# All shared chunks of a mixture-of-experts layer behind its expert tiles

### What does this kernel compute?

```python
x = x + _layernorm(L0_attn(_layernorm(x)))
x = x + _layernorm(L0_ffn(_layernorm(x)))          # 8 experts, all computed
x = x + _layernorm(L1_attn(_layernorm(x)))         # causal, 4 x 1024 tokens, 16 heads
x = x + _layernorm(L1_ffn(_layernorm(x)))

# L1_ffn: E = 16, K = 4, H = 128, I = 176, NS = 2
topk_idx, topk_w = _gate(x, gate_w, gate_bias)
y = sum over the 4 chosen experts e of w_e * (silu(x @ gate_e.T) * (x @ up_e.T)) @ down_e.T
y = y + silu(x @ shared_gate_w.T) * (x @ shared_up_w.T) @ shared_down_w.T
```

### What was edited?

All eight shared chunks run behind the expert tiles. Chunk 0 joins the chunks that add their result to the gathered sum (`SHARED_LAST`); chunk 7 keeps the other order. The load of the expert down weights is issued ahead of the first row tile's load instead of at the first shared chunk. The expert tiles take over the waits that the first shared chunk had. Apart from this, the normalisations N of chunks 6 and 7 at the start of the last attention layer are placed 14 instead of 4 units of the model behind their statistics.

```diff
-SHARED = ((0, 1), (1, CHUNKS))
-SHARED_LAST = range(1, CHUNKS - 1)
+SHARED_LAST = range(CHUNKS - 1)
...
-        add(("N", a, c), (("Q", a, c, 3) if a != 2 else ("Y3", 0, c, 3), 4), *([(("P1", pa, pc), 0)] if prev else []))
+        add(("N", a, c), (("Q", a, c, 3) if a != 2 else ("Y3", 0, c, 3), 14 if a == 2 and c >= CHUNKS - 2 else 4), *([(("P1", pa, pc), 0)] if prev else []))
...
-        for n, (c0, c1) in enumerate(((0, CHUNKS),) if m == 0 else SHARED):
-            for i in range(NT[m] * c0 - LOOK, NT[m] * c1):
+        for n, (c0, c1) in enumerate(((0, CHUNKS),) if m == 0 else ((0, 0), (0, CHUNKS))):
+            for i in range(NT[m] * c0 - LOOK, NT[m] * c1) if c1 > c0 else ():
...
             if m and n == 0:
-                until([(("Y0", 1, c1 - 1), 0)])
...
-                if kind == "up" and step[1:] == (1, 0):
-                    sp.wait_ge(summed, TB.runs[-1][5])
-                    sp.dma_start(DOWN, t_in["de"]).then_inc(down_in, 16)
                 if kind == "T0":
                     j, (p, n) = step[1], share(step[1])
+                    if j == 0:
+                        sp.wait_ge(summed, TB.runs[-1][5])
+                        sp.dma_start(DOWN, t_in["de"]).then_inc(down_in, 16)
...
                 if k == 1:
                     if j == 0:
-                        pe.wait_ge(gated, NT[1] * SHARED[0][1])
-                        pe.wait_ge(y_copied[1], SHARED[0][1])
+                        pe.wait_ge(e_in[1], 16 * len(experts1))
+                        pe.wait_ge(exped, PHASES[1][1])
+                        pe.wait_ge(evicted, len(TB.runs))
```

More of the change, by code:

```diff
@@ L1043, in up_product @@
                 else:
-                    if i == NT[1] * SHARED[1][0]:
+                    if i == 0:
                         pe.wait_ge(xt_copied, SHARE_AT[-1])
@@ L1059, in down_product @@
                         pe.wait_ge(y_copied[m], c - 1)
-                    if m and c == SHARED[1][0]:
+                    if m and c == 0:
                         pe.wait_ge(ht_copied, SHARE_AT[-1])
```

### Where does the old version spend its time?

The page is one execution under the profiler, slowest core; times in us unless marked ns, Lnnn a source line. Parts: engine busy times, 40 slices in busy tenths (PEclk is TensorE's granted clock), DMA queues, the critical chain, the costliest instruction groups (busy, mean ns, idle before and its releaser), DMA issues.

```text
span 2038.5 us, 34536 instructions
## 1 busy us (share of the span) xinstructions
PE 1747.3 (86%) x11590; PEld 642.7 (32%) x11590; DVE 915.5 (45%) x3060; ACT 1486.3 (73%) x1735; POOL 568.4 (28%) x683
## 2 busy tenths in 40 slices
PE   4898988889888888888899898698888788998991
PEld 1222222222212212222244343223222256656640
DVE  4244343233301101020267777546757467465377
ACT  3999999999999999999744444698878634433420
POOL 2231222221200010000002323343463733656074
PEclk9999999999999999999999999799999899999995
DMA  4534445453321010100001312333324133344222
GB/s 104 179 118 156 136 155 163 135 189 113 125 55 28 25 32 25 32 25 24 1 0 49 121 42 83 105 105 95 105 79 163 49 100 92 113 114 119 70 56 63
DMA packets 145237, 180.69 MB, mean 89 GB/s; under 512 B 18972, under 2 KB 118684, under 8 KB 139164
## 3 DMA queue, kind: packets, MB, share of 16 engines
q1 hardware_dynamic: 130771, 116.93, 19.8%
q0 software_dynamic: 14240, 60.84, 8.4%
HBM read 79.27 MB, written 98.44 MB: 87 GB/s over the span
## 4 chain that ended last, share of the span: by engine, by line
PE 39%; ACT 24%; issue 14%; DVE 12%; POOL 8%; DMA 1%; SPq 0%; DVEq 0%; ACTq 0%; POOLq 0%
ACT PR L834 24%; PE PS L1028 10%; PE PS L1093 5%; PE PS L1042 5%; PE PS L1070 5%; PE PS L1008 4%; POOL expert_rows L778 3%; PE PS L1110 3%; POOL PR L789 2%; PE PS L948 2%; POOL WT L789 2%; PE PS L1158 2%; PE PS L1100 1%; DVE PR L1676 1%; POOL PR L769 1%
## 5 line engine op out<-in xcount | busy, mean ns | idle before, releaser
L834 ACT ACTIVATE PR<-PS 128x1536 f32<-128x1536 f32 (+1 forms) x972 | 1195.6, 1402 | 90.5 <-PE PS L1008 89.5
L1028 PE MATMUL PS<-PR,VG 128*32 128x512 f32 (+3 forms) x5632 | 713.5, 586 | 41.4 <-POOL PR L769 27.2
L1008 PE MATMUL PS<-QG,KG 32*128 32x512 bf16 (+4 forms) x2816 | 374.6, 375 | 125.0 <-ACT PR L834 105.1
L1008 PEld LDWEIGHTS PS<-QG,KG 32*128 32x128 bf16 (+1 forms) x2816 | 95.0, 92 | 664.8 <-ACT PR L834 542.1
L1325 DVE COPY OSB<-PS 128x512 f32<-128x512 f32 x32 | 22.1, 691 | 436.6 <-PE PS L1028 436.6
L1028 PEld LDWEIGHTS PS<-PR,VG 128*32 128x32 f32 x5632 | 118.2, 109 | 228.8 <-issue 185.0
L725 POOL MEMSET VG<- 128x1024 f32 x37 | 35.2, 951 | 516.0 <-PE PS L1028 516.0
L1070 PE MATMUL PS<-PR,MW 128*128 128x512 f32 x304 | 158.7, 605 | 17.9 <-DVE PR L1676 14.7
L901 ACT ACTIVATE PR<-PS,b 128x512 f32<-128x512 f32 x128 | 87.5, 686 | 115.5 <-PE PS L1042 115.5
L778 POOL DMA_INDIRECT expert_rows<-WT,IDX x128 | 126.1, 985 | 103.5 <-DVE IDX L1417 68.2
L750 POOL TENSOR_TENSOR SQ<-QKF 128x512 bf16<-128x512 f32 (+1 forms) x22 | 29.7, 1351 | 446.4 <-issue 216.4
(11 more groups left out here) (218 smaller groups left out, 1853.1 us busy)
## 6 DMA issues: line engine op xcount, KB each, us to landing
expert_rows<-WT POOLq DMA_DIRECT2D x42, 1024.0 KB, 5.7
KG<-k_rows SPq DMA_DIRECT2D x64, 256.0 KB, 3.2
KG<-k_rows SPq DMA_DIRECT2D x32, 512.0 KB, 3.8
KG<-expert_rows SPq DMA_DIRECT2D x158, 64.0 KB
expert_rows<-KG SPq DMA_DIRECT2D x158, 64.0 KB
QG<-q_rows SPq DMA_DIRECT2D x64, 128.0 KB, 3.5
QG<-q_rows SPq DMA_DIRECT2D x32, 256.0 KB, 5.2
q_rows<-PT SPq DMA_DIRECT2D x16, 192.0 KB, 2.8
```

Source lines behind the costliest of these rows:

```text
L834: act.activation(PR[:, at:at + n, :], PS[:, bank:bank + n, :], ACT.Exp, scale=LAYERS[a].scale).then_inc(exped, 1)
L1008: last = pe.matmul(PS[:, slot(e) + n, col:col + CHUNK - off], KG[k][r0:r0 + rows, h // L.hps, kt * P:(kt + 1) * P], QG[k][r0:r0 + rows, h ...
L1028: last = pe.matmul(PS[32 * h:32 * h + 32, ACC, off:CHUNK], VG[:, v, kt, h, :], PR[:, (TB.at[u] + h) % RINGS[a], col:col + CHUNK - off], st ...
```

### How fast was the old version?

| what | value |
|---|---|
| median of three executions | 2046.29 us |
| lowest and highest | 2036.63 and 2046.67 us |
| the profiled execution's own time | 2040.28 us |
| its span | 2038.5 us |
| TensorE matmul busy | 1747.3 us (86%) |
| ScalarE busy | 1486.3 us (73%) |
| VectorE busy | 915.5 us (45%) |
| GpSimd busy | 568.4 us (28%) |

### What happened to the run time?

Slower: a run takes 0.63% more time than it did.

The changed kernel takes 2056.35 us (2052.14 to 2063.73, six executions), the kernel before 2045.03 us in the same comparison (2036.63 to 2046.67, six). The ratio is 1.0063 with a 95% interval from 1.0045 to 1.0081: slower by 0.63%.

The account below looks back on a forecast made before the run. Limits: a weights-and-rows transfer behind attention, then the expert tiles, then gathers and VectorE at the end. 2046.3 + 1 (clock) + 5 (tail) - 1 (tiles) - 4 (later normalisations) gave about 2047 us, range 2034 to 2060.

Parts of the forecast that it names:

- within 0.5%: Whole kernel: the time stays within 0.5% of the kernel before; chance 0.60.
- the case to which 0.23 was given: Whole kernel: slower by over 0.5%; chance 0.23.
- a way to the slow side: Tail and expert tiles: all 9 us of VectorE work queue behind the last gather, routing between tiles costs 5 more; about 2060.
- the tail's 5 us: Behind the expert tiles: the moved chunk brings VectorE about 9 us of work, of which 5 us are lost.
- 1 us gained: Expert tiles: taking the first chunk's normalisation out of them may give back 1 us.
- 1 us lost to a lower clock: First expert tiles: they may run at the lower clock for a while, an estimated 1 us lost.
- Nothing gained at the start: Behind the last attention layer: row tiles still queue behind the expert weights, so removing the chunk there gains nothing.
- the forecast 1641: Start of the expert tiles: first tile expected at the same time as before, about 1641 us, TensorE idle ahead of it.
- The two later normalisations gain 4 us: Last attention layer: exponentials run ahead on ScalarE, removing the first wait and some 2 us of the second; 4 us gained.
- about half may fit into waits: Tail: about half of the roughly 9 us of moved VectorE work fits into its waits, leaving 5 us lost.

### Why was the prediction right and where it was wrong?

The prediction was 2047 us, no change, with a range from 2034 to 2060, and "within 0.5%" as the likeliest outcome. The time, 2056.35 us, lies in the range; the ratio of 1.0063 lies just beyond that bound, in the case to which 0.23 was given. The upper end of the range stood for a way to the slow side that the prediction described: the moved VectorE work queues up behind the last gather, and routing work that ran beside the first shared chunk falls between the expert tiles. The runs show both. So the mechanism was named, but as the less likely case. In the sum itself two terms were wrong: the tail's 5 us were 10.0, and the expert tiles, at 1 us gained and 1 us lost to a lower clock, took 6.5 us more.

**Nothing gained at the start: right.** The prediction said that the first expert tile cannot start earlier relative to the attention layer, because its rows queue behind the 1,408 KB of expert weights, which wait for the last attention product (the weights' load is issued 1.56 us ahead of the rows' in the kernel before). In the changed kernel the rows landed 10.38 us after their issue (10.82 before), and TensorE waited 12.1 us for them (2.1 before). The first tile came at 1635.9 us and not at the forecast 1641, since the attention layer ended earlier. The Trainium skill, page "DMA: Bandwidth & Descriptors", section "Queues, rings and completion order", says that each DMA engine consumes the descriptors of a ring in order; the trace agrees, with rows of 64 KB that take 10.38 us behind the weights. The 1 us of lower clock that was set down for the first tiles was not isolated by a run; the granted clock was 0.78 in their first ten microseconds, and 0.83 before.

**The two later normalisations gain 4 us: right.** The wait of 2.13 us is gone and that of 6.45 us is down to 2.98. Put alone into the kernel before, this part made it 5.9 us faster, ratio 0.9971 [0.9961, 0.9981]. In the profiles the row loads came 2.9 us sooner after the start of the last attention layer with this part alone, and 3.9 us sooner in the changed kernel.

**The tail, 5 us lost: too small, and its mechanism only half right.** The prediction took 9 us of moved VectorE work and let half of it vanish in waits. The tail grew by 10.0 us, from 103.7 to 113.7. The step that failed is "about half may fit into waits": the list is fixed at build time, and a wait takes only what stands at that place in it. In the changed kernel 22 instead of 13 parts of normalisations stand behind the last weighing of gathered rows, and VectorE waits 2.20 and 1.26 us for gathers ahead of them. From the last weighing to the end are 17.5 to 17.6 us with 13 parts, in four kernels, and 27.5 to 27.8 us with 22 parts, in four others. With chunk 0's normalisation left out, 4.5 us of VectorE work, the tail stayed at 113.6 us. With nine parts moved earlier in the list, and no work taken away, the last 17.5 us were as before and the tail fell to 108.9. It did not fall to 103.7, since VectorE then came to the last weighing 3.0 us later behind the last gather, and the last gather itself ended 2.5 us later, which no row puts down to VectorE. So the place in the list explains the 10.0 us, and another place gives back about half of them. The Trainium skill, page "TensorE: Matmul & The Clock Gate", section "Architectural detail: the array is 16× 32×32, not 1× 128×128", says that VectorE's queue is a strict first-in-first-out one; the trace agrees, with 2.20 us waited for a gather while independent normalisations stood behind.

**The expert tiles, 1 us gained: wrong.** They took 6.5 us more. Taking a normalisation out of them was priced; what else had run beside the first shared chunk was left out of the sum. It is the routing of the second share. In the changed kernel VectorE stood 13.02 us for the first tile before it went on with it, so the step that came 7.6 us behind the issue of the row loads came 13.7 us behind it, and the last scatter 154.7 instead of 147.6 us. The tiles came to the end of the first share about as long after the row loads as before (148.6 and 146.6 us). There SyncE waited for the last scatter ahead of the first row load of the second share, the stores behind it in SyncE's list waited too, and ScalarE and then TensorE stood for 5.4 and 4.4 us, followed by ten microseconds at 0.66 of the clock. With 8 scatters left out the tile stretch of the changed kernel fell by 9.4 us, and that of the kernel before by 2.6. This is the prediction's own way to the slow side, "as much as 5 us more" from routing between the tiles, but by a path that it did not name, the late scatters. That the scatters' lateness costs this time is shown by the run without 8 of them; that the routing's new place makes them late is read from the lists and the trace.

**The main cause** of the slower kernel is the move of shared chunk 0. Its work made nine more parts of normalisations stand behind VectorE's last weighing, which lengthened the tail by 10.0 us. And the chunk had filled a wait for a transfer that stayed, with routing beside it; without it the routing and the scatters came later, and the expert tiles waited for them (6.5 us). In the profiles the row loads came 4.6 us earlier against this, 3.9 us of it within the last attention layer, where the later normalisations act.

### What carries over to other kernels?

Work that fills the wait for a transfer is free where it stands. Before moving it, look for what else its steps carry, here the routing that a later wait hangs on. With static lists, do not count an engine's idle time as room: look at which entries stand behind the last event that comes from outside, here the last gather, since those come on top at the end. And a load that waits, in a list which also holds stores, stops the producers of those stores.

### What did the runs show of the hardware?

A stall of 5.4 us on ScalarE went with some 7 to 9 us in the tiles: TensorE came out of it with a granted clock of 0.66 in the next ten microseconds and did 34 matmuls instead of 56. Most scatters and gathers of 128 rows on GpSimd are busy 0.95 to 0.98 us and stand 0.30 us behind the one before; single ones take up to 1.8 us. The 32 of the fourth batch are 40.5 us. Without 8 of them the kernel before took 3.3 us less and the changed one some 10.
